# Attention's row of maxima: one transfer from SBUF into the stack, in place of two through DRAM

## The edit

The write to DRAM and the read back become one transfer from `shiftT` into row 72 of `Qs`, issued where the first one was. The DRAM rows, their semaphore and the sync engine's wait between the two are gone. ScalarE, which reuses `shiftT` for the next sequence, now waits for the transfer into the stack, where it waited for the write to DRAM.

```diff
@@ -86,7 +86,6 @@
-    shift_rows = [nc.dram_tensor(f"shift_rows{i}", [H, T], BF16).ap() for i in range(NBUF)]
@@ -111,7 +110,6 @@
-    shift_out = [sem(ctx, f"shift_out{h}") for h in range(2)]
     shift_in = [[sem(ctx, f"shift_in{h}_{i}") for i in range(NBUF)] for h in range(2)]
@@ -207,12 +205,8 @@
             side_data(sp, j, c, f"shift{half}")
-            sp.dma_start(shift_rows[p][heads, :].rearrange("h (t k) -> (h t) k", t=TPB), shiftT[:, half, :]
-                         ).then_inc(shift_out[half], 16)
-            wait_alone(sp, shift_out[half], 16 * b + 16)
             sp.dma_start(Qs[p][SHIFT_ROW:SHIFT_ROW + 1, heads, :].rearrange("p h t -> p (h t)"),
-                         shift_rows[p][heads, :].rearrange("(o h) t -> o (h t)", o=1)
-                         ).then_inc(shift_in[half][p], 16)
+                         shiftT[:, half, :]).then_inc(shift_in[half][p], 16)
@@ -432,7 +426,8 @@
             if on(j, c, lag - 1):
-                act.wait_ge(shift_out[half], 16 * b)
+                _, pp, pn = seq(j, c, lag - 1)
+                wait_alone(act, shift_in[half][pp], 16 * pn + 16)
             nc.scalar.activation(shiftT[:, half, :], src[0:H, 0:P], ACT.Copy).then_inc(drained, 1)
```

## What the kernel has to compute

```python
def _L0_attn_ref(x, W_qkv, b_qkv, W_o, b_o):
    qkv = x @ W_qkv.T + b_qkv
    qkv = qkv.reshape(b, t, 3, N_HEADS, D_HEAD)
    Q, K, V = jnp.moveaxis(qkv, 2, 0)
    ...
    scores = jnp.einsum('bhqd,bhkd->bhqk', Q, K) / np.sqrt(D_HEAD)
    causal = jnp.triu(jnp.full((t, t), -jnp.inf, dtype=scores.dtype), k=1)
    attn = jax.nn.softmax(scores + causal, axis=-1)
    O = jnp.einsum('bhqk,bhkd->bhqd', attn, V)
    O = O.transpose(0, 2, 1, 3).reshape(b, t, d)
    return O @ W_o.T + b_o
x = L0_attn_x
x = x + _L0_attn_ref(_layernorm(x, axis=-1), L0_attn_W_qkv, ...)
```

## The kernel as it stood

| | |
|---|---|
| median of the runs | 1502.26 us |
| the profiled execution | 1505.44 us, span 1503.7 us |
| busy, TensorE matmul | 1198.0 us (80%) |
| busy, VectorE | 962.3 us (64%) |
| busy, GpSimd | 730.9 us (49%) |
| busy, ScalarE | 599.3 us (40%) |
| `q1` queue, the sync engine's transfers among its traffic | 110080 packets, 99.86 MB, 25.4% of 16 engines' span |

### Its profile

The page is one execution under the profiler, slowest core; times in us unless marked ns, Lnnn a source line. Parts: engine busy times, 40 slices in busy tenths (PEclk is TensorE's granted clock), DMA queues, the critical chain, the costliest instruction groups (busy, mean ns, idle before and its releaser), DMA issues. The chain is left out here.

```text
span 1503.7 us, 33419 instructions
## 1 busy us (share of the span) xinstructions
PE 1198.0 (80%) x9398; PEld 901.1 (60%) x9399; DVE 962.3 (64%) x2795; ACT 599.3 (40%) x1399; POOL 730.9 (49%) x947
## 2 busy tenths in 40 slices
PE   1688888888878888699899967888886268999871
PEld 1466666666656665366566635766665167888640
DVE  3476776777677764765466625788865595777533
ACT  0255565555555554111244412434452103555310
POOL 4466666666666653002255447654321005555476
PEclk9898998999999998799999959999998557999996
DMA  9544454444544441700133311011000002334325
GB/s 200 124 115 108 119 125 111 110 120 117 122 115 113 120 122 38 260 4 13 26 83 77 71 40 29 20 51 30 15 15 15 29 0 53 75 79 75 61 52 153
DMA packets 119681, 120.57 MB, mean 80 GB/s; under 512 B 20400, under 2 KB 107456, under 8 KB 114592
## 3 DMA queue, kind: packets, MB, share of 16 engines
q1 hardware_dynamic: 110080, 99.86, 25.4%
q0 software_dynamic: 9536, 19.90, 7.0%
HBM read 72.89 MB, written 41.05 MB: 76 GB/s over the span
## 5 line engine op out<-in xcount | busy, mean ns | idle before, releaser
L586 DVE TENSOR_REDUCE neg_max<-s 128x2 f32<-128x512 f32 (+1 forms) x384 | 252.0, 683 | 105.7 <-PE s L302 105.3
L449 ACT ACTIVATE probs<-st 128x512 f32<-128x512 f32 x384 | 221.6, 593 | 191.1 <-PE st L323 182.2
L615 POOL TENSOR_SCALAR_AFFINE_SELECT probs<-probs 128x512 f32<-128x512 f32 x256 | 160.8, 637 | 181.1 <-ACT probs L449 180.8
L1073 POOL DMA_INDIRECT e_xs<-table,e_at x170 | 161.2, 948 | 133.1 <-DVE e_h L1185 60.9
L323 PE MATMUL st<-Qs,Ks 73*128 73x256 bf16 (+1 forms) x1024 | 160.3, 262 | 49.0 <-DMA Qs<-shift_rows 48.2
L302 PE MATMUL s<-Ks,Qs 128*128 128x128 bf16 (+1 forms) x1536 | 164.0, 234 | 36.8 <-DMA Qs<-q_parts 35.4
L1131 PE MATMUL e_gb<-e_gu,e_xsT 128*128 x522 | 181.0, 458 | 0.1
L302 PEld LDWEIGHTS s<-Ks,Qs 128*128 128x128 bf16 (+1 forms) x1536 | 124.7, 105 | 62.3 <-DMA Qs<-q_parts 23.7
L1168 ACT ACTIVATE e_gate<-e_gb,e_xs 128x128 f32<-128x128 f32 (+1 forms) x261 | 94.5, 398 | 113.4 <-PE e_gb L1131 113.2
L1179 DVE COPY e_hT<-e_hb 128x256 f32<-128x256 f32 x170 | 72.2, 424 | 82.3 <-PE e_hb L1140 81.8
L344 PE MATMUL o<-probs,V 128*32 128x256 f32 (+1 forms) x2048 | 116.2, 347 | 0.3 <-POOL probs L615 0.3
(11 more groups left out here) (212 smaller groups left out, 2377.2 us busy)
## 6 DMA issues: line engine op xcount, KB each, us to landing
Ks<-k_parts SPq DMA_DIRECT2D x96, 192.0 KB
Qs<-q_parts SPq DMA_DIRECT2D x64, 192.0 KB
e_sorted_y<-e_ys SPq DMA_DIRECT2D x41, 256.0 KB
Qs<-q_parts SPq DMA_DIRECT2D x32, 200.0 KB
k_parts<-parts SPq DMA_DIRECT2D x32, 192.0 KB, 2.1
q_parts<-parts SPq DMA_DIRECT2D x32, 192.0 KB, 2.4
table<-xn SPq DMA_DIRECT2D x32, 132.0 KB, 2.1
table<-xn SPq DMA_DIRECT2D x8, 528.0 KB, 3.8
```

What stands on the lines that cost most here:

```text
L449: nc.scalar.activation(probs[g][:, part * 512:(part + 1) * 512], st_bank[i % ST_BANKS][:, :], ACT.Exp, scale=scale).then_inc(exp_done, 1)
L586: nc.vector.tensor_reduce(by_tile[:, t, h1:h1 + nh], s_bank[i % S_BANKS][:, 0:nh * (t + 1) * P].rearrange("p (h k) -> p h k", h=nh), AX.X, ...
L615: nc.gpsimd.affine_select(out=tile, in_=tile, compare_op=ALU.is_ge, fill=0.0, base=0, pattern=[[0, GH], [1, P]], channel_multiplier=-1).th ...
L1073: nc.gpsimd.indirect_dma_start(out=xs[u][:, :], out_offset=None, in_=m.table, in_offset=bass.IndirectOffsetOnAxis(ap=at[c][:, u:u + 1], ax ...
```

## Measured

Change in run time: +0.85%.

The changed kernel takes 1513.97 us (median of 7 runs, 1509.69 to 1519.26) against 1500.69 us for the kernel before (7 runs): a ratio of 1.0085, 95% interval 1.0069 to 1.0102. It is slower by 0.85%, where 1470 us was forecast.

A forecast was written before the change was run, and what follows sets the result against it. TensorE was taken to set the pace in attention, with two stops at each iteration's head. 0.7 us plus 0.3 us gave 1.0 us x 32 = 32 us saved, so 1470 us was predicted, range 1454 to 1488 us.

The forecast's parts named there:

- The removed wait: TensorE's head stop for the row of maxima: direct transfer lands near 315.5, saving the second hop's 1.38 us, 44 us at most.
- The stack loads were to start 0.5 to 0.8 us earlier: Sync engine, ahead of the stack loads: no wait for the other half's first hop, estimated 0.3 us for each iteration.
- Durations held fixed: In attention on TensorE: an iteration of 17.2 us was taken to lose 1.0 us, with no term for a changed clock.
- The loop that limits: Projections of Q and K, split and write, next iteration's loads, then scores: spans two iterations, so 1.4 us saves 0.7 us each.
- lower bound: Attention's smallest expected gain, 22 us: 0.7 us for each iteration if the loop spanning two iterations gets no shorter otherwise.
- The named way to the slower side: Direct transfer into one partition takes 1.5 us or more longer than first hop; time 1510 us; slower by over 0.5%: 0.04.

## Review

### Why the prediction was wrong

**The main cause.** The stop at the head of each iteration went, as intended, but TensorE ran only as far as the transposes of the attention output `On`, waited there 1.5 us in every iteration, and then worked at half clock on the very stretch that GpSimd and VectorE wait for in turn. That stretch, from the transposes of `On` to GpSimd's first split of Q and K into parts, grew from 6.41 to 7.87 us. Two spare 128x256 products in each of TensorE's two new stops, which compute nothing that is used, raised the granted clock from 0.89 to 0.99 (100 to 500 us), brought the stretch back to 6.44 us and took the changed kernel from 1.0085 to 0.9872 of the time before, 1513.97 to 1482.29 us. The same products in the kernel before made it slower, 1.0096.

**The removed wait: right.** The forecast was that the direct transfer lands when the first of the two old transfers did and that the 1.38 us of the second are saved. TensorE's wait for the row of maxima fell from 38.5 us in 25 iterations to 0.6 us in 3 waits, and the wait for the stack loads from 13.2 to 2.6 us. The stack loads were to start 0.5 to 0.8 us earlier, since the sync engine no longer waits between the transfer of the other half's maxima and them. From the issue of that transfer to the first load it was 2.16 us before and 1.74 us after, as means from 100 to 540 us: 0.4 us earlier.

**Durations held fixed: the step that failed.** The sum took every duration of TensorE as fixed, so a slower clock stood in it at nothing, and this turned the gain into a loss. The granted clock from 100 to 500 us went from 0.94 to 0.89, by estimate 48 us at 1.2 GHz to 88 us, and what was slow changed place. Before, the half-speed stretch followed the stop at the head, and the part from the transposes of `On` to the first split had the full clock in 24 of 25 iterations (6.13 to 6.47 us). After, it had 1.00 in 2 of 25 (6.46 and 6.47 us), 0.78 in 17 (7.38 to 7.68 us) and 0.64 or 0.65 in 6 (8.96 to 9.14 us). The Trainium skill, in "TensorE: Matmul & The Clock Gate", section "What's actually happening", says that a gate passes half or all of the clock by how busy TensorE has lately been. The trace agrees: stretches at 0.51 and 0.52 come behind the stops, and with the stops filled they are nearly gone.

**The loop that limits: wrong too, at little cost.** The forecast took the projections, their split and write, and the stack loads as the loop that would hold part of the gain, and had 22 us as a lower bound. The loop that closed first runs through GpSimd and VectorE: masked exponentials, the split of Q and K, `ln_rstd`, `xn`, `On`, its transposes on TensorE, the next scores. From the first split to the next transposes of `On` it takes 10.0 us in nearly every iteration after the change, against 10.69 us on average before. So all that the freed head could give was 0.69 us for each iteration. At fixed durations that is 22 us over 32 iterations and about 1480 us: the lower bound again, reached by another loop, which is luck. The changed kernel with its clock kept up by the spare products took 1482.29 us. TensorE's stops didn't shrink, they moved: 66.3 us in 25 iterations before, 51.7 us of it at the head, and 64.5 us in 24 after, 60.6 us of it before the transposes of `On` and `xn`. That the place of `On`'s transposes counts only after the change is shown by moving them behind one more unit of scores: 1.5% faster than the change alone, and 0.9996 (0.9979 to 1.0014) in the kernel before.

**How much slower.** Gain and loss together, -0.69 and +1.46 us, make an iteration 0.8 us longer in the steady part (17.09 to 17.88 us), which would be 25 us over 32 iterations. The changed kernel is only 13 us slower. In the two traces it is ahead at the third transposes of `On` (109.5 us against 114.5), 12.5 us behind at the 28th (556.2 against 543.7) and 8.1 us behind at the last (611.0 against 602.9). These traces are of executions only 4.3 us apart (1509.70 and 1505.44 us), where the medians are 13.3 us apart, so they don't add up to the 13 us. The time varies with the clock: of the seven runs of the changed kernel the profiled one has the highest granted clock over the whole kernel (0.894), and the slowest, 1519.26 us, has 0.887.

**The named way to the slower side: not it.** It was a direct transfer that takes 1.5 us longer than the write to DRAM; it landed sooner, 5.2 us after its issue against 6.9 us in the iteration read. The time ended near the 1510 us given there, for another reason. A second suspect fell too. With the rows of the table written earlier, VectorE's first scaling of `xn` runs beside GpSimd and took 766 ns (median) where it had taken 346. With the sync engine's wait put back and the direct transfer kept, it took 354 ns, and the kernel still took 1512.01 us.

**What stays open.** In the kernel before, the spare products raised the clock to 0.99 too and the time still rose by 1%. They take 2.2 us of TensorE in each iteration there, and the stretch from `On`'s transposes to the first split had the full clock already; how much of their cost the clock paid back elsewhere was not parted. The 1482 us are also not the floor of the change, since the products themselves take TensorE's time.

### What to carry to other kernels

A stop in an in-order engine that is removed is a gain only up to the next thing that this engine must wait for: write down every loop through the other engines, with its length, before the removed time is counted, and take the longest of them as the new iteration. The durations in it hold only at the clock at which they were read. Where the engine is TensorE, ask also where the remaining stops will stand and what is computed right behind them, because that is what may run at half clock: about the same 2.7 us of stops per iteration cost more ahead of the exponentials that others wait for than at the head. If such a stop can't be removed, moving the stopped work behind work that is ready (here 1.5%) or filling the stop (here 2.1%) took back the loss and gave a part of the gain (0.9938 and 0.9872 of the time before).

### What the runs showed of the hardware that was not expected

- In the changed kernel half clock came behind stops of 1.2 and 1.5 us, in an iteration in which TensorE is otherwise busy: a mean of 0.66 from 303 to 308 us and 0.51 from 321 to 328 us, in two iterations of the same shape. The same stretch of work took 6.5, 7.6 or 9.1 us, at a mean clock of 1.00, 0.78 or 0.64.
- Work that is thrown away can pay: 4 spare products for each iteration, and the kernel with the change is 2.1% faster.
- VectorE's scaling of a 128x128 fp32 tile took 346 ns (median) in the kernel before and up to 1287 ns beside GpSimd's 1154 ns parts operation. The Trainium skill, in "SBUF — State Buffer", section "Who interferes with whom", says that the two share a pair of ports under an exclusive lock. The durations fit that. They are not what made the kernel slower: with a median of 354 ns again it still took 1512.01 us.
